# The first hop of a Chebyshev layer formed transposed, in a four-layer graph network on one core

## What was changed

The first hop is computed transposed (`cheb_hop`): x is the stationary operand and adj the moving one, with 512 columns, four units of 24 matmuls for a pair in place of eight rows of 24 with 256. Its result goes through ACT (`copy_uc`) and is multiplied with the weights (`cheb_products`), and then through one split instead of two. x itself is split for it (`part_high`, `part_low`). The tiles of the next pair's attention stand at other places in the order of all three engines. The square begins with its first piece, and its tiles follow one place later than before; four of the row maxima of an earlier stage (`maximum`) move into the square. At the first pair the blocks of adj are read in by two DMA queues in place of one. The diff is cut to its core.

```diff
--- before.py
+++ after.py
...
-        SQ_TILES = {0: (2, 3), 1: (4, 5), 2: (6, 7), 5: (8, 9), 6: (10, 11), 7: (12, 13), 8: (14, 15)}
-        SQ_SHIFT = {7: 4, 10: 5, 13: 6}
-        SQ_MAXIMA = (2, 2, 2, 1, 0, 2, 2, 2, 3, 0, 4, 4, 3, 3, 1, 1)
-        assert sum(SQ_MAXIMA) == 4 * NB
+        SQ_TILES = {0: (0, 1), 1: (2, 3), 2: (4, 5), 3: (6, 7), 6: (8, 9), 7: (10, 11), 8: (12, 13), 9: (14, 15)}
+        SQ_SHIFT = {2: 3, 5: 4, 11: 5, 14: 6}
+        SQ_MAXIMA = (0, 5, 3, 7, 0, 0, 0, 2, 2, 6, 0, 2, 1, 2, 2, 4)
...
-        HOP_TILES = {0: (3, 4), 1: (5, 6), 2: (7,), 4: (8, 9), 5: (10, 11), 6: (12, 13), 7: (14, 15)}
+        HOP_TILES = {(0, 0): (3,), (0, 1): (4, 5), (1, 0): (7,)}
+        HALF_TILES = {0: (6,), 1: (8,)}
+        ROW_TILES = {0: (9, 10), 1: (11, 12), 2: (13,), 3: (14, 15)}
         x_in = [sem(f"x_in{p}") for p in range(PAIRS)]
...
-            def cheb_first(p, ib):
+            def cheb_hop(p, half, s):
+                if half == 0:
+                    pe.wait_ge(part_lo_done, S * p + s + 1)
+                if p == 0 and s == 0:
+                    pe.wait_ge(a_lo_done, 4 * half + 4)
+                b = bank("uc", p, half, s)
+                for jb in range(NB):
+                    for n, (lo, a) in enumerate(((0, at_hi), (0, at_lo), (1, at_hi))):
+                        last = nc.tensor.matmul(ring[:, b, :], x_part(s, lo)[:, jb, :],
+                                                a[:, jb, half * HALF:(half + 1) * HALF],
+                                                start=(jb == 0 and n == 0), stop=(jb == NB - 1 and n == 2))
+                ready(last, "uc", p, half, s)
+            def cheb_products(p, ib):
                 if p == 0 and ib == 0:
                     pe.wait_ge(w2_ready, 1)
-                pe.wait_ge(freed["a"], order[place["t", p, ib // 2]])
+                if ib % 4 == 0:
+                    pe.wait_ge(freed["a"], order[place["uc", p, ib // 4, S - 1]])
                 b = bank("y", p, ib)
-                ready(times_w(b, ib, w2[:, 0, :], True), "y", p, ib)
-            def cheb_row(p, hop, ib):
-                if p == 0 and hop == 0:
-                    pe.wait_ge(a_lo_done, ib + 1)
-                b = bank("h", p, hop, ib)
+                for s in range(S):
+                    nc.tensor.matmul(ring[:, b, s * D:(s + 1) * D], x_tc[:, ib, s, :], w2[:, 1, :], start=True, stop=False)
+                    last = nc.tensor.matmul(ring[:, b, s * D:(s + 1) * D], u_tc[:, s, ib * P:(ib + 1) * P], w2[:, 0, :],
+                                            start=False, stop=True)
+                ready(last, "y", p, ib)
+            def cheb_row(p, ib):
+                b = bank("h", p, ib)
                 for jb in range(NB):
                     if ib == 0:
-                        before = place["y", p, jb] if hop == 0 else place["h", p, 0, jb]
-                        pe.wait_ge(freed["d"], order[before])
+                        pe.wait_ge(freed["d"], order[place["y", p, jb]])
                     for n, (a, lo) in enumerate(((at_hi, 0), (at_hi, 1), (at_lo, 0))):
-                        nc.tensor.matmul(ring[:, b, 0:S * D], a[:, jb, ib * P:(ib + 1) * P], z(hop, lo)[:, jb, :],
+                        nc.tensor.matmul(ring[:, b, 0:S * D], a[:, jb, ib * P:(ib + 1) * P], z(lo)[:, jb, :],
                                          start=(jb == 0 and n == 0), stop=False)
-                ready(times_w(b, ib, w2[:, hop + 1, :], False), "h", p, hop, ib)
+                for s in range(S):
+                    last = nc.tensor.matmul(ring[:, b, s * D:(s + 1) * D], x_tc[:, ib, s, :], w2[:, 2, :],
+                                            start=False, stop=(s == S - 1))
+                ready(last, "h", p, ib)
...
-            attend(0)
-            attend(1)
             for u in range(2 * NB):
                 square(u)
                 if u == 0:
-                    turn_shift(3)
                     turn(PAIRS - 1, 0)
                 if u == 1:
                     heads(PAIRS - 1, 0)
             for p in range(PAIRS):
                 more = p + 1 < PAIRS
...
+                if more:
+                    for t in range(3):
+                        attend(base + t)
                 cheb_transposes(p)
-                if more:
-                    attend(base)
-                for ib in range(NB):
-                    cheb_first(p, ib)
-                    if more and ib % 4 == 3:
-                        attend(base + 1 + ib // 4)
+                for half in range(2):
+                    for s in range(S):
+                        cheb_hop(p, half, s)
+                        if more:
+                            for t in HOP_TILES.get((half, s), ()):
+                                attend(base + t)
+                    for ib in range(4 * half, 4 * half + 4):
+                        cheb_products(p, ib)
+                    if more:
+                        for t in HALF_TILES[half]:
+                            attend(base + t)
                 if p == 0:
                     turn_shift(B - 1)
                 for ib in range(NB):
-                    cheb_row(p, 0, ib)
+                    cheb_row(p, ib)
                     if more:
-                        for t in HOP_TILES.get(ib, ()):
+                        for t in ROW_TILES.get(ib, ()):
                             attend(base + t)
-                for ib in range(NB):
-                    cheb_row(p, 1, ib)
...
+            def part_high(p, s):
+                act.wait_ge(unit_ready, (place["uc", p - 1, 1, s] if p > 0 else place["sq", 2 * NB - 3 + 2 * s]) + 1)
+                act.wait_ge(norm1_done, S * p + s + 1)
+                nc.scalar.activation(x_part(s, 0), pair_of(p)[:, :, s, :], ACT.Copy).then_inc(part_hi_done, 1)
+            def copy_uc(p, half, s):
+                u = place["uc", p, half, s]
+                if (p, half, s) == (0, 0, 0):
                     act.wait_ge(shift_ready, B)
-                u = place["y", p, ib] if k == 0 else place["h", p, 0, ib]
                 act.wait_ge(unit_ready, u + 1)
-                nc.scalar.activation(z(k, 0)[:, ib, :], ring[:, u % RING, 0:S * D], ACT.Copy).then_inc(z_hi_done, 1)
+                nc.scalar.activation(u_tc[:, s, half * HALF:(half + 1) * HALF], ring[:, u % RING, :],
+                                     ACT.Copy).then_inc(freed["a"], 1)
+            def high(p, ib):
+                u = place["y", p, ib]
+                act.wait_ge(unit_ready, u + 1)
+                nc.scalar.activation(z(0)[:, ib, :], ring[:, u % RING, 0:S * D], ACT.Copy).then_inc(z_hi_done, 1)
...
             for p in range(PAIRS):
                 more = p + 1 < PAIRS
                 base = S * NB * (p + 1)
-                for t in range(NB // 2):
-                    copy_t("t", p, t)
-                for ib in range(NB):
-                    high(p, 0, ib)
-                    if p == 0 and ib in (1, 6):
-                        plain_high(ib // 4)
+                if p == 0:
+                    plain_high(0)
+                    plain_high(1)
+                copy_t("t", p, 0)
+                copy_t("t", p, 1)
+                if p == 0:
+                    plain_high(2)
+                copy_t("t", p, 2)
+                copy_t("t", p, 3)
+                if p == 0:
+                    plain_high(3)
+                else:
+                    norm2(p - 1, 0)
+                if more:
+                    expo(base + 3)
+                copy_uc(p, 0, 0)
+                if more:
+                    expo(base + 4)
+                    expo(base + 5)
+                copy_uc(p, 0, 1)
+                for ib in range(4):
+                    high(p, ib)
+                if p == 0:
+                    for n in range(4, NB):
+                        plain_high(n)
+                if more:
+                    expo(base + 6)
+                    expo(base + 7)
+                copy_uc(p, 1, 0)
+                if p > 0:
+                    norm2(p - 1, 1)
+                copy_uc(p, 1, 1)
+                if more:
+                    expo(base + 8)
+                for ib in range(4, NB):
+                    high(p, ib)
                 if p == 0:
                     copy_shift(B - 1)
                 if more:
-                    for t in HOP_TILES[0]:
+                    for t in range(9, 13):
                         expo(base + t)
-                for ib in range(NB):
-                    if p == 0 and ib + 2 < NB:
-                        plain_high(ib + 2)
-                    high(p, 1, ib)
-                    if p > 0 and ib == 3:
-                        norm2(p - 1, 1)
-                    if more:
-                        for t in HOP_TILES.get(ib + 1, ()):
-                            expo(base + t)
-                if more:
                     norm1(S * p + S)
+                    expo(base + 13)
+                    part_high(p + 1, 0)
+                    expo(base + 14)
+                    expo(base + 15)
```

(163 more changed lines are left out.)

7 lines of the change are left out of this document (2 added, 5 removed).

## The program it belongs to

```python
x = layernorm(x + relation(x, adj))      # (si + sj + adj * w_r + g_b) @ x @ weight + bias
x = layernorm(x + attention(x, adj))     # softmax over the neighbours, 8 batches
x = layernorm(x + chebyshev(x, adj))     # relu(concat of hops @ Theta + bias), 2 hops
x = layernorm(x + conv(x, adj))          # powers 1 to 3 of adj, times weights
# chebyshev: x1 = adj^T x ; x2 = 2 adj^T x1 - x ; both again with the same adj, then
#            relu([x, x1, x2, x1, x2] @ Theta + bias)
```

## Baseline

| what | value |
|---|---|
| time before, median of 3 (lowest to highest) | 927.38 us (927.09 to 928.95) |
| the profiled execution's own time | 929.21 us |
| its span | 927.4 us |
| busy: PE, PE weight loads, DVE, ACT, GpSimd | 872.8, 800.0, 534.7, 295.9, 140.1 us |
| 190 to 201 us (into the square): PE busy, DVE busy | 4.07 of 11.00, 10.62 of 11.00 us |
| 201 to 216 us: PE busy, granted clock | 11.51 of 15.00 us, 0.80 |
| 320 to 339 us (out of the square): PE busy, DVE busy | 14.64 of 19.00, 18.55 of 19.00 us |
| 339 to 399 us (first Chebyshev pair): PE busy | 52.76 of 60.00 us (three stretches added) |
| 438 to 524 us (second pair): PE busy, DVE busy | 84.49 of 86.00, 64.50 of 86.00 us |
| 524 to 613 us (third pair): PE busy, DVE busy | 87.26 of 89.00, 59.60 of 89.00 us |
| 613 to 672 us (last pair, no tiles): PE busy, DVE busy | 58.72 of 59.00, 19.56 of 59.00 us |

### Profiler output for the unedited kernel

The page is one execution under the profiler, slowest core; times in us unless marked ns, Lnnn a source line. Parts: engine busy times, 40 slices in busy tenths (PEclk is TensorE's granted clock), DMA queues, the critical chain, the costliest instruction groups (busy, mean ns, idle before and its releaser), DMA issues.

```text
span 927.4 us, 14578 instructions
## 1 busy us (share of the span) xinstructions
PE 872.8 (94%) x5963; PEld 800.0 (86%) x5963; DVE 534.7 (58%) x1348; ACT 295.9 (32%) x599; POOL 140.1 (15%) x202
## 2 busy tenths in 40 slices
PE   6999999968999979899999999999989999999996
PEld 5989897967888868899999999999978888888885
DVE  2664577787399977977695769541413032124554
ACT  3243433336234344344343435333122222210000
POOL 0031112121132240123021302110110000002222
PEclk9999999989999999999999999999989999999999
DMA  9242404112355344010102000000930000191033
GB/s 305 70 184 89 173 24 138 48 55 104 119 178 192 128 155 134 30 70 1 47 24 69 1 1 1 1 1 1 282 81 1 1 1 1 48 290 25 1 91 90
DMA packets 70546, 75.49 MB, mean 81 GB/s; under 512 B 3728, under 2 KB 60368, under 8 KB 69456
## 3 DMA queue, kind: packets, MB, share of 16 engines
q1 hardware_dynamic: 61872, 49.19, 17.8%
q0 software_dynamic: 7168, 25.17, 8.0%
q10 hardware_dynamic: 1440, 0.20, 0.1%
HBM read 50.34 MB, written 24.22 MB: 80 GB/s over the span
## 4 chain that ended last, share of the span: by engine, by line
PE 75%; DVE 15%; ACT 5%; issue 2%; DMA 2%; ACTq 0%; POOL 0%; POOLq 0%; SPq 0%; DVEq 0%
PE ring L701 14%; PE ring L725 10%; PE ring L600 9%; PE ring L751 9%; PE att L651 9%; PE ring L665 5%; DVE r_plain L1262 4%; DVE r_plain L1265 3%; PE ring L671 3%; PE ring L737 3%; PE ring L739 3%; DVE unwanted L1243 2%; PE ring L573 2%; PE ring L627 2%; ACT r_plain L962 1%
## 5 line engine op out<-in xcount | busy, mean ns | idle before, releaser
L701 PE MATMUL ring<-r,at_hi 128*128 128x256 f32 x1024 | 192.4, 288 | 0.0
L701 PEld LDWEIGHTS ring<-r,at_hi 128*128 128x128 f32 x1024 | 159.5, 192 | 0.1
L701 PE MATMUL ring<-r,at_lo 128*128 128x256 f32 x512 | 145.0, 283 | 0.0
L651 PE MATMUL att<-h_ext,r_plain 128*128 128x129 f32 x1024 | 126.5, 280 | 17.0 <-ACT r_plain L962 16.8
L651 PEld LDWEIGHTS att<-h_ext,r_plain 128*128 128x128 f32 x1024 | 120.6, 195 | 21.0 <-ACT r_plain L962 14.7
L962 ACT ACTIVATE r_plain<-r_plain,e_d 128x1024 f32<-128x1024 f32 x64 | 73.1, 1149 | 124.4 <-DVE r_plain L1265 124.4
L701 PEld LDWEIGHTS ring<-r,at_lo 128*128 128x128 f32 x512 | 98.1, 192 | 0.0
L600 PE MATMUL ring<-r,at_hi 128*128 128x256 f32 x512 | 96.0, 288 | 1.6 <-DVE at_lo L1195 1.6
L725 PE MATMUL ring<-at_hi,r 128*128 128x512 f32 x256 | 83.2, 402 | 4.0 <-issue 4.0
L1347 DVE TENSOR_TENSOR r<-ring,r 128x256 fp32r<-128x256 f32 x32 | 13.5, 423 | 127.3 <-ACT r L1032 127.3
L1262 DVE SCALAR_TENSOR_TENSOR r_plain<-r_plain,e_d 128x1024 f32<-128x1024 f32 x64 | 81.6, 1275 | 3.7 <-issue 3.5
(11 more groups left out here) (132 smaller groups left out, 1367.0 us busy)
## 6 DMA issues: line engine op xcount, KB each, us to landing
r_plain<-shift_row SPq DMA_DIRECT2D x8, 1024.0 KB, 5.5
square_kept<-r POOLq DMA_DIRECT2D x32, 256.0 KB, 2.6
xq<-in_x_dram SPq DMA_DIRECT2D x8, 512.0 KB, 7.3
r_plain<-in_adj_dram SPq DMA_DIRECT2D x8, 512.0 KB, 9.5
transposed_kept<-at_hi POOLq DMA_DIRECT2D x8, 512.0 KB, 3.9
transposed_kept<-at_lo POOLq DMA_DIRECT2D x8, 512.0 KB, 4.7
r_plain<-dst_row SPq DMA_DIRECT2D x8, 512.0 KB, 3.7
r_plain<-in_adj_dram POOLq DMA_DIRECT2D x8, 512.0 KB, 4.8
```

The source lines that it names most:

```text
L651: last = nc.tensor.matmul(att[:, k0, k * (D + 1):(k + 1) * (D + 1)], pt(g)[:, (b0 + k) * P:(b0 + k + 1) * P], h_ext[:, b % S, jb, :], star ...
L701: nc.tensor.matmul(ring[:, b, 0:S * D], a[:, jb, ib * P:(ib + 1) * P], z(hop, lo)[:, jb, :], start=(jb == 0 and n == 0), stop=False)
```

## On the chip

The edit cost 4.6% of the run time.

The changed kernel takes 971.68 us (median of 4, 970.25 to 971.96) against 927.62 us before (a median of 4 too, one run more than in the table above): 44.1 us slower, ratio 1.0462 with a 95% interval of 1.0443 to 1.0481. In the profiled executions it is 970.25 against 929.21 us, and the spans differ by 41.0 us.

The account below looks back on a forecast made before the run. TensorE was taken to bound the Chebyshev pairs (87.26 of 89.00 us busy in the third), DVE never far behind. Terms -4.6 - 10 + 13 + 10 + 4.5 + 6 + 3 - 10 = +12 us gave 938 us, between 919 and 949.

Parts of the forecast that it names:

- transposed hop, less matmul time: First hop of each Chebyshev pair: 21.8 us transposed against 23.0 us in rows, 4.6 us gained over four pairs.
- square begins with its first piece: Entry into the square: TensorE's 3.01 and 4.05 us tile waits and the 0.80 clock behind them go, about 10 us gained.
- seventh tile behind DVE's splits: In three Chebyshev pairs the seventh tile's scores follow the first half's last split on DVE: 4.4 us each, 13 us lost.
- three tiles at two pair boundaries: Tiles of the pair after next follow the last rows on DVE; TensorE wants three first: two boundaries at 5 us lost.
- norm ahead of the last pair: The third pair boundary waits for stats and norm, 4.5 us lost.
- waits among the rows: DVE lags among the rows of the Chebyshev pairs, 2 us a pair, 6 us lost.
- four blocks for the first unit: The first transposed hop waits for four split blocks instead of one, 3 us more.
- the old gaps between 353 and 672 us: The Chebyshev pairs' old gaps go, 10 us gained.
- the prediction's other outcome, 915 us: DVE keeps its four-tile lead, waits come to a third of 36.5 us, kernel near 915 us; chance of faster 0.25.

## Looking back

### Why the prediction was wrong

It forecast 938 us, 12 us slower by its sum, from 919 to 949; the kernel takes 971.68 us, 44.1 us slower. The direction was right and the mechanism mostly, the size was not. The step that failed is the price of a wait: the sum charged TensorE's waits with their own length and set the half clock behind them at nothing. It measured 13.9 us. Two smaller terms were too low as well: the longer wait ahead of the first transposed unit (6.7 us for 3) and the wait for ACT's copies (3.4 us for nothing).

**The main cause.** TensorE, busy nearly all the time in the Chebyshev layer before, now waits there at fixed places for DVE, ACT and the loads of adj, and behind each long wait it runs at half clock for a stretch. Its idle time rose by 33.3 us over the whole kernel. Filling the waits with idle matmuls, which makes no input ready earlier, won 13.9 us: that is the clock's share. Making attention tiles earlier in the order of DVE and ACT and loading the first four blocks of adj by the early queue, all at once, won 29.9 us, to 941.78 us. The two gains overlap, since a wait that goes takes the slow clock behind it along; they are not to be added. The square's part of the change alone makes the kernel before 8.3 us faster (919.73 us), so the loss lies wholly in the Chebyshev part, about 52 us.

In the table a tile is a block of attention scores, which DVE makes with two instructions and ACT with one exponential, and which TensorE uses between the hops; a boundary is the step from one pair of batches to the next. Term by term, forecast and measured (waits from the trace after):

| term | forecast us | measured us |
|---|---|---|
| transposed hop, less matmul time | -4.6 | -4.5 (21.83 against 8 x 2.87 in the last pair, four times) |
| square begins with its first piece | -10 | -8.3 (put in alone) |
| seventh tile behind DVE's splits | +13 | +14.4 (5.29 + 4.56 + 4.57) |
| three tiles at two pair boundaries | +10 | +12.7 (2 x 6.36) |
| norm ahead of the last pair | +4.5 | +3.8 |
| waits among the rows | +6 | +5.9 (0.87 + 0.40 + 0.29 + 0.40 a pair) |
| four blocks for the first unit | +3 | +6.7 (13.07, against 1.37 + 2.99 + 1.98 before) |
| the old gaps between 353 and 672 us | -10 | -9.0 |
| products wait for ACT's copy | none | +3.4 (5 x 0.69) |
| half clock behind the waits | none | +13.9 |

The measured column adds up to 39.0 us; the profiled executions differ by 41.0 and the medians by 44.1 us. The rest is not attributed, and the rows are not quite separate. With the square's part put in alone the waits behind the square were already 3.3 us shorter (1.72 + 1.36 us for the 6.34 before), and the row on the four blocks subtracts these again. The 13.9 us are the whole price of the clock behind the filled waits, though the kernel before paid a little of the kind too (a clock of 0.88 from 339 to 353 us).

- **The missing term is the clock.** After 4.56 us of idle time the granted clock was 0.50, the lower level of 1.2 GHz, from 478 to 481 us; the seventh tile took 3.81 us, where a tile without a wait shows 1.95, and the unit behind it 5.85 instead of 5.46. The first transposed unit, after 13.07 us, took 7.83 instead of 5.46. The prediction had the same thing in its own rows, a clock of 0.80 behind the two waits at the entry into the square. It counted on that one to go and on no other to come, and it did not go: behind the wait for the norm, which stayed, the clock was 0.84 over the same 15 us. The Trainium skill, page "TensorE: Matmul & The Clock Gate", section "HAM oscillation — how this bites in real kernels", describes a kernel whose repeated waits for loads make every stretch of matmuls start cold. The trace here agrees for the long waits: in the 8 us from the first transposed unit the clock was 0.69 (344 to 352 us), and 1.00 once the wait ahead of it was filled.
- **The waits on tiles, norm and rows were found and sized right.** A tile needs 1.28 + 1.22 us of DVE and 1.15 us of ACT, and where its scores stand behind a split that waits for TensorE's products, TensorE waits for all of it. These four terms, 33.5 us by forecast, came to 36.8 us; the prediction's other outcome, 915 us, would have needed waits of a third of the forecast. With the seventh tile made before the splits, the kernel took 956.90 us and the wait did not return in the second and third pair. In the first pair 4.30 of the 5.29 us came back at the next unit, which waits for the splits of adj's blocks 4 to 7: there the forecast had the size right, but the tile is not the only cause.
- **"The first transposed hop waits for four split blocks instead of one, 3 us more" was too small.** It waits 13.07 us, 6.7 us more than the old start did. Half the first four blocks came by GpSimd's queue, which issues 5.7 us later than the sync queue because it first stores the last piece of the square. DVE was no sooner ready: it worked without a gap until 337.9 us, 5.0 us of it on the four maxima that the change had put behind the square's last piece (one stood there before), and then took 6.5 us to the end of the fourth split, 1.7 of them idle. With blocks 0 to 3 on the early queue and a tile's scores moved behind their splits the wait was 9.77 us and the kernel took 968.20 us.
- **The wait of the products for ACT's copy, 0.69 us at five places, was not counted.** The transposed result goes through ACT before it is multiplied with the weights, and TensorE waits for the last copy of a half.
- **That the square's term came out close, 8.3 us for 10, is partly luck.** The two waits of 3.01 and 4.05 us went as forecast. The clock's part did not come (with the square's part put in alone, 0.81 from 201 to 216 us), and a wait of 2.57 us for the square's last block was new; in their place the waits behind the square became 3.3 us shorter, which the prediction had not counted.
- **The hop itself gave what was forecast and no more**, 1.1 us a pair. In the last pair, which has no tiles among its matmuls, the stretch from the first transpose to the last row takes 60.9 us (652.99 to 713.94) against 58.4 us before (613.28 to 671.72): the slow transposes behind the norm's wait (3.53 us for 1.75) and two waits for copies eat the gain.

What stays open: with the tiles and blocks moved the kernel is still 22 us above the one that has the square's part alone. Its trace shows 9.69 and 4.30 us at the first pair's blocks, 3.90 us at each of the first two boundaries and 3.81 us at the last norm, each with slow matmuls behind it. Part of the 9.69 us is again a matter of places, for the maxima still stand ahead of the block splits on DVE; moving them was not tried. Beyond that, the transposed form needs half of adj's blocks before it starts, and after the last tile of a pair only four rows are left to hide attention's end and norm, where a whole second hop was there before. That these needs are the transposed hop's own price is read from the traces; a placement without them was not tried.

### What to carry to other kernels

In a kernel where one engine is nearly always busy, a change that saves 1 us a stage is decided by the waits it makes: go through the other engines' program orders and ask, at each place, whether what the busy engine wants next stands behind something that waits for that same engine. Price a TensorE wait of several us with the half-clocked matmuls behind it, not with its own length; here it added 13.9 us to some 33 us of new idle time. Test the parts of a compound change singly: here the 8.3 us that the square's new beginning won were hidden under the loss.

### What the runs showed of the hardware that was not expected

Behind short waits TensorE kept its pace, behind long ones it did not. Behind waits of 0.87 and 0.40 us the next tile showed 2.05 us, where one without a wait showed 1.95; behind 3.90, 4.56 and 5.29 us it showed 3.81 us (once 3.50), and cutting the boundary's wait from 6.36 to 3.90 us left the slow tile behind it. In between the length alone did not decide: behind 3.01 us in the kernel before, at the entry into the square, the tile showed 2.05 us, and behind 2.98 us in the changed one, at the square's last block, the clock was 0.66 (311 to 316 us). The windows view of the changed kernel (length, busy us and instructions of PE, PEld, DVE, ACT, POOL, then granted clock, DMA share, GB/s):

```profile
...
201.00:216.00 15.00, 15.00 (x91) 14.04 (x91) 9.17 (x10) 7.17 (x14) 1.99 (x3) 0.84 0.21 62
...
344.00:352.00 8.00, 7.47 (x24) 5.98 (x25) 5.27 (x5) 0.20 (x1) 0.00 (x0) 0.69 0.01 2
...
444.00:452.00 8.00, 8.00 (x54) 8.00 (x55) 7.90 (x7) 2.02 (x3) 2.06 (x2) 0.75 0.00 0
...
478.00:481.00 3.00, 3.00 (x15) 3.00 (x15) 0.91 (x1) 1.15 (x1) 0.00 (x0) 0.50 0.82 281
...
```

And where the long waits were filled with plain fp32 matmuls of the identity into unused PSUM columns, the clock stayed up (0.988 over the whole execution, 0.962 without them), in the windows view of that kernel:

```profile
...
346.00:354.00 8.00, 8.00 (x43) 6.93 (x44) 4.74 (x4) 2.22 (x3) 0.00 (x0) 1.00 0.01 2
436.00:448.00 12.00, 11.44 (x102) 11.28 (x102) 11.76 (x16) 7.47 (x12) 5.21 (x5) 1.00 0.00 1
...
```

The first 8 us behind the first unit's wait ran at a clock of 1.00; in the changed kernel the same place, 344 to 352 us, ran at 0.69.
